# Causal attention on one core: score products on two 64-row halves of the array, into two banks, from a key block matrix of half the size

## The diff under test

The block matrix holds four heads' columns per half of the partitions, 512 columns for eight heads in place of 1024. Heads 0 to 3 of the eight lie on partitions 0 to 63, heads 4 to 7 on 64 to 127, and a product over 64 partitions gives four heads' scores. Both groups of a pair are made at one place in TensorE's program, at even `g`, after both banks have been read. The mask that selects the heads (`foldmask`) is made once.

```diff
-        kblock = part(0, 4096, of=keys).rearrange("p (s k j c) -> p s k j c", s=2, k=KB, j=8)
+        kblock = part(0, 2048, of=keys).rearrange("p (s k j c) -> p s k j c", s=2, k=KB, j=4)
+        foldmask = sb("foldmask", [P, 4])
...
-            def scores(t, s, g):
-                if g == 0:
+            def scores(t, s, k):
+                if k == 0:
                     pe.wait_ge(qT_ready, t + 1)
                     pe.wait_ge(kb_ready, t + 1)
-                if since(t, 1) or g >= 2:
-
-                    pe.wait_ge(s_used, t * 4 + (g - 1))
-                mm(bank(2 + g % 2), identb[:, :], causal[:, :, :].rearrange("p j c -> p (j c)"),
-                   start=True, stop=False)
-                mm(bank(2 + g % 2), qT[:, s, g // 2, :],
-                   kblock[:, s, g // 2, (g % 2) * 4:(g % 2) * 4 + 4, :].rearrange("p j c -> p (j c)"),
-                   start=False, stop=True).then_inc(s_done, 1)
+                if since(t, 1) or k:
+
+                    pe.wait_ge(s_used, t * 4 + 2 * k)
+                for r in range(2):
+                    mm(bank(2 + r), identb[:, :], causal[:, :, :].rearrange("p j c -> p (j c)"),
+                       start=True, stop=False)
+                for r in range(2):
+                    heads = slice(64 * r, 64 * r + 64)
+                    mm(bank(2 + r), qT[heads, s, k, :], kblock[heads, s, k, :, :].rearrange("p j c -> p (j c)"),
+                       start=False, stop=True).then_inc(s_done, 1)
...
                 for g in range(4):
-                    if enters:
-                        scores(t, s, g)
+                    if enters and g % 2 == 0:
+                        scores(t, s, g // 2)
...
-                    last = tt(kblock[:, s, k, :, :], bc(bank(1)[:, k * P:(k + 1) * P], 8, 0), bc(headmask, P, 1),
+                    last = tt(kblock[:, s, k, :, :], bc(bank(1)[:, k * P:(k + 1) * P], 4, 0), bc(foldmask[:, :], P, 1),
                               ALU.mult)
...
+            link(tt(foldmask[:, :], headmask[:, 0:4], headmask[:, 4:8], ALU.add))
             link(nc.vector.memset(Vx[:, :, :, HD], 1.0))
```

## What the kernel has to compute

```python
q, k = _rope(q, k)
scores = jnp.einsum('bqhd,bkhd->bhqk', q, k) * HEAD_DIM ** (-0.5)
causal = jnp.tril(jnp.ones((S, S), bool))
scores = jnp.where(causal[None, None], scores, jnp.finfo(scores.dtype).min)
attn = jax.nn.softmax(scores, axis=-1)
ctx = jnp.einsum('bhqk,bkhd->bqhd', attn, v).reshape(B, S, N_HEADS * HEAD_DIM)
x = x + ctx @ wo
```

## Baseline

| | us |
|---|---|
| median of 3 runs | 889.19 (887.65 to 889.4) |
| the profiled execution | 887.37 |
| its span in the trace | 885.0 |
| TensorE busy in the span | 766.8 |
| VectorE busy in the span | 656.2 |
| ScalarE busy in the span | 362.2 |

### Its profile

How to read it: one execution, slowest core, us unless ns; L and a number is a source line. 1 busy time by engine, 2 the same in 40 slices (tenths; PEclk the granted TensorE clock), 3 DMA queues, 4 the chain that set the end, 5 groups by cost and what they waited for, 6 DMA issues and landing times.

```text
span 885.0 us, 14115 instructions
## 1 busy us (share of the span) xinstructions
PE 766.8 (87%) x4534; PEld 544.9 (62%) x4534; DVE 656.2 (74%) x1188; ACT 362.2 (41%) x627; POOL 220.9 (25%) x220
## 2 busy tenths in 40 slices
PE   3997799998789999997668877787866999999997
PEld 1345466666668888886523433443445888888886
DVE  4996567675577777777779888888976666666665
ACT  2122233333422232222598787878863211211210
POOL 3750031240014344431500000000000344444440
PEclk9999699998589999999765555555556999999999
DMA  8200000000101111110069999888961011111111
GB/s 297 77 0 1 0 1 1 0 1 1 61 3 52 36 53 36 36 54 1 1 117 170 160 158 158 156 166 157 159 130 61 19 53 36 53 36 53 36 36 48
DMA packets 149043, 59.14 MB, mean 67 GB/s; under 512 B 137617, under 2 KB 143121, under 8 KB 149009
## 3 DMA queue, kind: packets, MB, share of 16 engines
q1 hardware_dynamic: 147904, 58.38, 30.5%
q10 hardware_dynamic: 1104, 0.34, 0.2%
HBM read 24.09 MB, written 1.05 MB: 28 GB/s over the span
## 4 chain that ended last, share of the span: by engine, by line
PE 61%; DVE 21%; issue 7%; ACT 4%; DMA 4%; DVEq 1%; POOL 0%; ACTq 0%; SPq 0%; POOLq 0%
PE psum L651 25%; PE psum L696 12%; DVE peaks L1511 11%; DMA area<-CT 3%; PE psum L788 2%; PE psum L687 2%; PE psum L487 2%; PE psum L813 2%; PE psum L523 2%; PE psum L574 2%; PE psum L488 2%; PE psum L490 2%; DMA keys<-in_conv 1%; PE psum L417 1%; PE psum L544 1%
## 5 line engine op out<-in xcount | busy, mean ns | idle before, releaser
L1635 POOL TENSOR_TENSOR wm_hi<-wm,unit 128x512 fp32r<-128x512 f32 x78 | 67.9, 871 | 482.0 <-PE psum L651 350.9
L1082 ACT ACTIVATE CT<-psum,nbias,qs 128x1024 int16<-128x1024 f32 x128 | 154.1, 1204 | 38.4 <-DVE nbias L1519 34.0
L788 PE MATMUL psum<-keys,area 96*128 96x512 bf16 x256 | 126.9, 599 | 42.8 <-ACT CT L1082 38.8
L1511 DVE TENSOR_REDUCE peaks<-psum 128x1 f32<-128x1024 f32 x128 | 155.6, 1216 | 8.9 <-PE psum L788 8.2
L651 PE MATMUL psum<-HT_hi,wm_hi 128*128 128x512 f32 x312 | 126.8, 406 | 0.2 <-ACT area L1038 0.2
L651 PE MATMUL psum<-HT_lo,wm_hi 128*128 128x512 f32 x312 | 124.9, 400 | 0.0
L651 PE MATMUL psum<-HT_hi,wm_lo 128*128 128x512 f32 x312 | 124.1, 398 | 0.0
L1038 ACT ACTIVATE area<-psum 128x512 f32<-128x512 f32 x78 | 46.4, 595 | 176.5 <-PE psum L651 176.5
L1416 DVE TENSOR_TENSOR area<-psum,area 128x512 f32<-128x512 f32 x78 | 53.9, 692 | 86.8 <-PE psum L651 64.9
L696 PE MATMUL psum<-wm_hi,hid_hi 128*128 128x256 f32 x312 | 101.6, 326 | 1.7 <-DVE hid_lo L1424 1.7
L802 PEld LDWEIGHTS psum<-VI,area 128*128 128x128 f16 x1024 | 56.7, 114 | 69.6 <-issue 61.7
(11 more groups left out here) (201 smaller groups left out, 1201.6 us busy)
## 6 DMA issues: line engine op xcount, KB each, us to landing
wm<-in_moe SPq DMA_DIRECT2D x39, 384.0 KB, 3.1
area<-CT SPq DMA_TRANSPOSE x128, 3.4
X<-in_x SPq DMA_DIRECT2D x1, 1024.0 KB, 8.2
CT<-in_ctxT SPq DMA_DIRECT2D x1, 1024.0 KB, 10.7
keys<-in_conv SPq DMA_DIRECT2D x1, 1024.0 KB, 13.9
out<-X SPq DMA_DIRECT2D x4, 256.0 KB, 2.2
rows<-in_rows SPq DMA_DIRECT2D x1, 792.0 KB, 12.8
wqkv<-in_wqkv SPq DMA_DIRECT2D x1, 768.0 KB, 8.7
```

The source lines that it names most:

```text
L788: last = mm(bank(logit_bank(n, h) + c), QS[:, u, :] if isinstance(u, int) else QS[:, bass.ds(u, 1), :].rearrange("p a c -> p (a c)"), KS[: ...
L1082: f(e16[:, h % 4, :], psum[:, at:at + 2, :].rearrange("p a n -> p (a n)"), ACT.Exp, bias=nbias[:, h % 4:h % 4 + 1], scale=qs[:, u:u + 1] i ...
L1511: red(peaks[:, h % 4:h % 4 + 1], psum[:, at:at + 2, :].rearrange("p a n -> p (a n)"), AX.X, ALU.max, negate=True).then_inc(peak_found, 1)
L1635: tt(wm_hi[:, slot, columns_], wm[:, slot, columns_], bass.AP(unit, 0, [[1, P], [0, n_]]), ALU.mult)\
```

## Timing with the edit

New time over old: 1.0067, so slower.

Over 20 executions each, the changed kernel took 896.93 us (887.61 to 901.82) and the kernel before 888.71 us (887.08 to 890.62): a ratio of 1.0067, 95% interval 1.0039 to 1.0094. The executions of the changed kernel fall into two groups, seven at 887.6 to 889.4 us with a mean granted clock of 0.836 to 0.846 and thirteen at 895.7 to 901.8 us with 0.823 to 0.836; the profiled one (897.37 us, span 895.3 us) is of the second group. The ratio stands close to that of the mean times, and the medians alone are 0.9% apart. The longest execution, 901.82 us at a clock of 0.823, counts as a slow run and is left out of the ratio.

A forecast was written before the change was run, and what follows sets the result against it. TensorE was taken to set the pace in the causal attention. Per tile -0.9 + 1.4 - 0.88 = -0.4 us, 3 us over eight, plus about 1 us from the key blocks: -4 us, so 885.0 us, range 877.5 to 892.0.

The forecast's parts named there:

- The cost of a score pair: Causal attention on TensorE: two groups' masks and scores take 1.72 us instead of 2.17, saving 0.45 a pair, 0.9 a tile.
- the middle two of the four records: Score pair on TensorE: records come in order, so only these overlap, giving 0.42 + 3 x 0.43 = 1.72 us.
- Wholly together: Score pair on TensorE: the case of both products fully overlapping, 0.42 + 0.87 = 1.29 us.
- The new wait: Attention tile: no scores follow two of four transposes, so TensorE waits about 0.7 us twice a tile, 1.4 us.
- The old gaps: Attention tile: TensorE's present gaps, 0.88 us in 15, should go because the double scores cover ScalarE's copies.
- The key blocks: Start of the attention: the key block product, 2.37 us on the chain, halves, saving about 1 us more.
- The other side: Attention: halves run one after the other, a tile gains 0.5 us plus half a microsecond handover; about 893 us; slower 0.27.

## Looking back

### Why the prediction was wrong

The forecast was 885.0 us, 4 us faster, from a sum of durations at the full clock.

- **The main cause, which the sum left out: TensorE's granted clock.** The sum took the clock of the steady tiles, 1.00, for the whole attention. In the profiled execution of the changed kernel it fell to 0.60 and 0.72 in the windows from 120 to 130 us and to 0.63 and 0.69 from 205 to 215 us, where the kernel before had 1.00. There a score pair lasts 2.08 us instead of 1.13. The stretch up to the first output projection grew from 41.57 to 46.78 us and the tail behind the steady tiles from 37.68 to 43.33, 10.9 us in all, against 1.0 us gained over four steady tiles.
- **What the falls go with: score products over half the rows, and early the waits as well.** The change makes the scores of two groups side by side, each on 64 rows, and leaves TensorE two waits a tile in which it made scores before. With the 64-row products put back to the old order, so that the waits closed, the clock still fell near 202 us, the tail took 45.25 us and the kernel 897.7 us. Adding beside each of them a second 64-row product, whose result nothing reads and which took no time, kept the clock at 1.00 there; the tail took 37.54 us and the kernel 892.7 us. With the pairs and their waits kept but products over 128 rows, the clock was kept too, and although every tile was 0.9 us longer (15.73 against 14.81) the ratio to the kernel before, 1.0065, was no worse than the change's 1.0067. So the waits by themselves lowered nothing. The early fall came only with both: the first stretch took 41.8 us with the 64-row products and no waits, and 41.8 us with the waits and 128-row products, as in the kernel before. Filling the waits with unread products brought the time to 889.7 us, while the late fall stayed in its profile. Changes of the row height alone, by a small 64-row product in every group, kept the clock at 1.00 to 215 us. Each of these clocks is that of one profiled execution.
- **The cost of a score pair was forecast as 1.72 us and is 1.59, and its parts were wrong.** I took only the middle two of the four records as running together. They run together wholly: two 64-row products last 1.06 us and one alone 1.05. Wholly together was put at 1.29 us, and what takes 0.3 us of that back is the change of the row height. For a single group it is 0.10 us behind the mask and 0.18 us on the product, 1.36 us in place of 1.08. The Trainium skill, "TensorE: Matmul & The Clock Gate", Part 3, The mechanism, says that products on different row groups overlap; the trace agrees, with starts 0.01 us apart. The Trainium skill, "TensorEngine Tiling (Array Packing)", Key Properties, says that a change of mode drains the engine; the trace agrees in that the change costs time, 0.28 us a group.
- **The new wait was right in the steady tiles.** Forecast were 0.7 us twice a tile behind the transposes; measured were 0.77 to 0.85 us there, and up to 1.17 and 1.57 us in single places at the two ends, which the sum took for steady tiles. The old gaps did go, and a steady tile changed by -0.26 us where -0.4 was forecast.
- **The key blocks were right and did not matter.** The key block product, half as large, was to save about 1 us at the start. It fell from 1216 to 681 ns, and TensorE's first wait for it from 2.54 to 1.47 us; the low clock behind it took more than that.
- **The other side was named for the wrong reason.** The forecast's way to a slower kernel, about 893 us, rested on halves that run one after the other. They do not. Its sum does not come out either: half a microsecond of wait and half of handover are 8 us over eight tiles, less 1 us for the key blocks, which makes 896 us and not 893. That 896 is near the measured 896.9 is chance, since neither the halves one after the other nor a clock at 1.00 throughout came about.

In seven of twenty executions the changed kernel took 887.6 to 889.4 us, about the time before and not 885, with a mean clock like that of the kernel before. No trace was taken of one of these, so that their clock held early and late is likely but not shown. What in the products the clock follows, beyond that doubling them restored it, is open too.

### What to carry to other kernels

Before taking work off TensorE where it sets the pace, look at the granted clock of the stretches at either end of the stage, where waits are many: a term of the sum is worth its rows only while the clock stays (a score pair took 1.13 us here at the full clock and 2.08 us at the low one). If a change gives a faster steady tile and a slower kernel, compare the clock by windows before looking for new waits. Products on two halves of the array can run in the time of one, but the changes of the row height around them have their price, here 0.28 us for a single group of mask and scores; so keep products of one height together.

### What the runs showed of the hardware that was not expected

- Work added to TensorE made the kernel faster twice: three unread mask products in each wait (896.9 to 889.7 us), and an unread 64-row product beside each 64-row product (897.7 to 892.7 us).
- The share of time in which TensorE's records are busy did not tell the clock: with 64-row products and no wait above 0.30 us it was busy for the whole of 195 to 200 us and the clock fell to 0.79 in the next 5 us; with 128-row products it was busy for 3.55 of the 5 us from 200 us on, with a wait of 1.45 us, and the clock stayed at 1.00.
- One small 64-row product of 16 columns between the mask and 128-row scores made its group 0.30 us longer (1.38 in place of 1.08), of which it takes 0.11 us itself, without any effect on the clock up to 215 us.
- Two 64-row fp32 products of 512 columns on different halves of the array, two records each, ran with their records in turn, 0.01 us apart, in the time of one.
